# A vision tower on eight cores: key-by-key products written into PSUM banks ahead of the first maxima, the position table spread over three banks, and the last expert stage given two banks for half of its up-projection

## The chip, the cores and the metric

The kernel is one program on the 8 cores of one Trainium2 chip (cores 0 to 3 are one die, 4 to 7 the other). Cores share no PSUM or SBUF and, in the stages that the change touches, exchange nothing: each works on its own part of the two images. The metric is the device time of an execution in microseconds (us), that of the slowest of the eight cores.

## The reference

Two images (2 x 64 x 64 x 64, float32) go through five blocks, each but the first added to its input:

```
h = involution(x)                                   # 3x3, weights made per position: conv, batch norm, relu, conv
h = h + attention(layernorm(h), beta)               # per image: softmax(Q K^T / 8 + bias) V
h = h + experts_gelu(layernorm(h))                  # one shared and 8 private experts, top 2
h = h + linear_attention(layernorm(h))              # causal, decay 0.99
h = h + ffn_block(layernorm(h))                     # causal attention in 4 heads, then 8 SwiGLU experts, top 2

# attention: the bias depends only on the distance of two tokens
bias = sum over n of beta[n] * cos(2 pi |i - j| / T[n])
# the experts of the last block
v    = rmsnorm(x, ln2_w);  probs = softmax(v @ router_w.T);  weights = top 2 of 8, normalised
out  = sum over e of weights[:, e] * ((silu(v @ w1[e].T) * (v @ w3[e].T)) @ w2[e].T)
return x + out
```

## The kernel before

The program is a row of stages on each core, each stage a block of code for each engine with semaphores between them; at a stage's end all engines meet. The order inside a stage is a list of steps written out by hand; every engine walks the same list and does its part of each step, so a step's place in the list sets its place in the queue of each engine.

**First stage** (`first_steps` and `first_stages`, from L83). PE makes the involution in four bands by products with shift matrices ("sum" steps: L244 to L253 into `inv_acc_ps`), DVE makes the tap products and adds the result to H ("gather", L417). Layer norm, the transposes ("flip", L263), keys (L899), queries (L903) and values of the first attention are begun in the same stage. The "spread" steps make the position bias table: four quarters of 436 columns, each one f32 product on PE (`spread_out`, L885; one product is two records in the trace) and one copy to SBUF on ACT (`keep`, L891). Quarters 0 and 1 go to the bank `y_ps[1]`, quarters 2 and 3 to `tap_ps[0]`. Each quarter after the first waits for the copy of the quarter before:

```
if i == 0:
    pe.wait_ge(self.spread_step, 4)
else:
    pe.wait_ge(self.spread_ready, i)
```

The stage's last steps are the first eight of the score maxima ("max": PE multiplies 128 queries by 1024 keys, L949, two products of half the array's rows that run side by side for each half of the bank pair; DVE adds the bias and takes the maximum, L955) and "queries" 0 to 3, in which POOL makes the low half of the split queries of a block of 512 (`low_queries`, L972). `q_whole` has two slots, so ACT, which writes it, waits for POOL from block 2 on. DVE casts the identity to two types (L448, L449) at its end.

**First attention** (`attention0_stage`). 8 more maxima for block 0 ("later maxima", in five bank pairs), then "turn" (PE transposes the negated maxima, L1048; ACT copies them to the row of `Q_extra`), then 16 exp steps a block: PE makes scores (L1059, L1060), ACT takes exp (L1101), PE multiplies the result by V (L1073), while the maxima of the next block run in between. POOL adds the value bias to H at the start.

**Middle.** Expert stage 0 (`moe_stage` with `gated=False`), linear attention, second attention.

**Root-mean-square norm** (`split_norm_stage`, tiles named `rms_`). For each of two groups of tiles: ACT squares, DVE reduces and scales (L493, L495), ACT takes the square root (L517), DVE the reciprocal and two products and a cast (L498 to L506), POOL the low half, PE transposes, ACT copies out.

**Last expert stage** (`moe_stage` with `gated=True`). Eleven units of the eight experts' hidden columns (8 x 170 columns in pieces of 128). "up" (n, 0) and (n, 1) are the two halves of SwiGLU, each in its own bank pair (`up[0]`, `up[1]`); ACT takes silu of the first (L2191), DVE multiplies by the second (L2266). The gating runs on DVE beside the first units, with an Exp on ACT (L2166); "turn" transposes the gates (L2122), they go through DRAM and come back, spread over all partitions, into five `gate_wide` buffers. "gate" (n) multiplies unit n by its gates (L2034), three units behind "up"; "down" (n) multiplies by the second weights (L2142), four units behind. At the end PE transposes the sum (L2151), DVE adds it to H (L2283), POOL adds the residual (L2219) and SP stores.

## Time and profile before

| | us |
|---|---|
| three runs | 924.7, 848.83, 901.51 |
| their median | 901.51 |
| the profiled execution, its own time | 851.66 |
| its span (core 6, first to last instruction) | 849.7 |
| spans of cores 0 to 7 | 846.7, 844.3, 840.1, 849.5, 844.6, 847.5, 849.7, 841.8 |
| granted PE clock of cores 0 to 7, mean | 0.911, 0.924, 0.921, 0.921, 0.918, 0.917, 0.915, 0.918 |
| PE busy on core 6 | 735.4 (87%) |
| DVE, ACT, POOL busy on core 6 | 518.2 (61%), 391.0 (46%), 204.5 (24%) |

The durations below come from the profiled execution, on core 6, the slowest of its eight. A time in the trace is measured from the start of that core's span. The granted clock is a share of PE's full 2.4 GHz: 1.00 is 2.4 GHz, 0.50 is 1.2 GHz.

### The profile page before, as it was taken

The numbers are of one execution on the slowest core, as the hardware profiler recorded it, in microseconds if no ns is written. First come the engines' busy times: TensorE is split into PE (matmuls) and PEld (weight loads), VectorE is DVE, ScalarE is ACT, GpSimd is POOL, SyncE is SP. The second block draws the span as 40 slices with busy tenths as digits, with TensorE's granted clock in tenths as the row PEclk, the third lists the DMA queues.
The fourth block names the chain that finished last, engine by engine and source line by source line (L and its number), as shares of the span: only waits on it lengthen the run. The fifth ranks groups of instructions, "written<-read, shape, count | busy, mean of one in ns | idle before, by whom it ended". The sixth has DMA issues, their size and how long they took to land. (4 is left out here: it accounts for less than half of the span.)

```text
span 849.7 us, 10434 instructions; the slowest of 8 cores (840.1 to 849.7 us)
## 1 busy us (share of the span) xinstructions
PE 735.4 (87%) x3894; PEld 273.6 (32%) x3894; DVE 518.2 (61%) x932; ACT 391.0 (46%) x487; POOL 204.5 (24%) x239
## 2 busy tenths in 40 slices
PE   5784699999999999996899999499667999997575
PEld 2330133333333333332222222187453333322111
DVE  3958555656666565313669685535879999701555
ACT  2155245354453544555655556013334546596421
POOL 4725300302101010013925032132458101010100
PEclk9986599999999999998999999869857999999588
DMA  6000300000000000005533416050000000000062
GB/s 152 3 1 3 84 1 1 1 1 0 1 1 1 1 0 4 1 4 126 201 89 113 151 51 198 0 116 1 0 1 1 1 1 2 1 1 2 5 219 66
DMA packets 15146, 34.12 MB, mean 40 GB/s; under 512 B 5485, under 2 KB 7922, under 8 KB 14663
## 3 DMA queue, kind: packets, MB, share of 16 engines
q1 hardware_dynamic: 15096, 33.45, 13.7%
q8 instruction: 31, 0.51, 0.3%
q14 instruction: 19, 0.16, 0.1%
HBM read 32.55 MB, written 0.43 MB: 39 GB/s over the span
## 5 line engine op out<-in xcount | busy, mean ns | idle before, releaser
L955 DVE CUSTOM_DVE_ANT_0 at_with_bias<-at_max_ps,at_spread 128x1024 bf16<-128x1024 f32 x115 | 140.8, 1225 | 94.0 <-PE at_max_ps L949 94.0
L1101 ACT ACTIVATE at_probs<-at_exp_ps 128x1024 f32<-128x1024 f32 x128 | 124.3, 1021 | 137.8 <-PE at_exp_ps L1060 137.8
L1073 PE MATMUL at_o_ps<-at_probs,at_V 128*64 128x512 f32 x512 | 124.2, 606 | 0.0
L2034 DVE TENSOR_TENSOR moe_hidden<-moe_hidden,moe_gate_wide 128x2048 f32<-128x2048 f32 (+1 forms) x43 | 88.2, 2065 | 36.1 <-DMA moe_gate_wide<-moe_gates_scratch 28.4
L1059 PE MATMUL at_exp_ps<-at_Q,at_K 128*128 128x512 f16 x256 | 99.7, 389 | 0.0
L1060 PE MATMUL at_exp_ps<-at_Q_extra,at_K_extra 97*128 97x512 f16 x256 | 99.2, 388 | 0.0
L2185 ACT ACTIVATE moe_hidden<-moe_up,moe_b 128x1024 f32<-128x1024 f32 x72 | 76.9, 1112 | 45.7 <-PE moe_up L2110 44.6
L2142 PE MATMUL moe_o_ps<-moe_hidden,moe_w 128*64 128x512 f32 x332 | 84.3, 626 | 11.4 <-DVE moe_hidden L2034 10.9
L1680 ACT ACTIVATE at_probs<-at_exp_ps 128x1024 f32<-128x1024 f32 (+1 forms) x80 | 74.2, 939 | 40.3 <-PE at_exp_ps L1640 24.2
L574 POOL TENSOR_TENSOR ln_centred<-H,ln_stats 128x256 f32<-128x256 f32 (+1 forms) x11 | 14.0, 1270 | 279.4 <-DVE ln_stats L569 279.4
L1759 DVE TENSOR_REDUCE at_mx<-at_max_ps 128x1 f32<-128x512 f32 x112 | 70.4, 683 | 3.0 <-PE at_max_ps L1618 2.4
L2108 PE MATMUL moe_up<-X,moe_w_high 128*128 128x512 f16 x188 | 61.7, 416 | 4.2 <-ACT moe_hidden L2185 2.7
L949 PE MATMUL at_max_ps<-at_K,at_Q_extra 64*128 64x512 f16 x115 | 46.4, 403 | 13.4 <-DVE at_mx L955 8.4
L1618 PE MATMUL at_max_ps<-at_KT,at_QT 128*128 128x512 f16 x144 | 50.7, 398 | 6.4 <-DVE at_mx L1756 3.5
L1635 PE MATMUL at_exp_ps<-at_QT,at_KT 128*128 128x512 f16 (+1 forms) x160 | 48.4, 363 | 1.4 <-DMA at_QT<-at_nm_turned 0.7
L1073 PEld LDWEIGHTS at_o_ps<-at_probs,at_V 128*64 128x64 f32 x512 | 31.1, 136 | 52.0 <-issue 39.2
L949 PE MATMUL at_max_ps<-at_K,at_Q 64*128 64x512 f16 x115 | 46.4, 404 | 0.0
L1653 PE MATMUL at_o_ps<-at_probs,at_V 128*32 128x256 f32 (+1 forms) x640 | 46.3, 369 | 0.0
L1059 PEld LDWEIGHTS at_exp_ps<-at_Q,at_K 128*128 128x128 f16 x256 | 25.4, 99 | 42.5 <-issue 15.3
L2142 PEld LDWEIGHTS moe_o_ps<-moe_hidden,moe_w 128*64 128x64 f32 x332 | 20.4, 139 | 57.7 <-issue 32.5
L949 PEld LDWEIGHTS at_max_ps<-at_K,at_Q_extra 64*128 64x128 f16 x115 | 10.7, 93 | 76.7 <-DVE at_mx L955 48.6
L2110 PE MATMUL moe_up<-X,moe_w_low 64*128 64x512 f16 x94 | 32.4, 407 | 1.8 <-DVE moe_hidden L2266 1.4
(323 smaller groups left out, 1013.7 us busy)
## 6 DMA issues: line engine op xcount, KB each, us to landing
moe_gate_wide<-moe_gates_scratch SPq DMA_DIRECT2D x40, 512.0 KB, 5.7
moe_whole<-moe_w_dram SPq DMA_DIRECT2D x2, 704.0 KB, 8.5
moe_whole<-moe_w_dram SPq DMA_DIRECT2D x2, 576.0 KB
moe_gate_wide<-moe_gates_scratch SPq DMA_DIRECT2D x6, 192.0 KB, 3.3
inv_rows<-x_rows_dram SPq DMA_DIRECT2D x4, 264.0 KB, 5.5
inv_chan<-x_chan_dram SPq DMA_DIRECT2D x2, 512.0 KB, 7.0
at_KT<-at_rest_dram SPq DMA_DIRECT2D x1, 1024.0 KB
moe_w<-moe_w_dram SPq DMA_DIRECT2D x1, 576.0 KB
```

Of the source, the lines that this page charges most:

```text
L949: mm = pe.matmul(bank[:, a, :], (self.Q if a else self.QX)[rows, qs], self.K[rows, ks], start=True, stop=True)
L955: return dve.tensor_tensor_reduce(self.with_bias[:, scratch, :], bank[:, :, :].rearrange("p a q -> p (a q)"), self.spread[:, start:start + ...
L1059: pe.matmul(exp_ps[n_exp % 2][:, a, :], K[:, keys], Q[:, qs], start=True, stop=False)
L1060: mm = pe.matmul(exp_ps[n_exp % 2][:, a, :], KX[0:SCORE_ROWS, keys], QX[0:SCORE_ROWS, qs], start=False, stop=True)
L1073: mm = pe.matmul(o_ps[half(a), :], V[:, tile, b, :], probs[:, n_pv % PROBS, a, :], start=(u == 0), stop=(u == UNITS - 1))
L1101: act.activation(probs[:, n % PROBS, :, :], exp_ps[n % 2][:, :, :], ACT.Exp, scale=1 / SCORE_SCALE).then_inc(exp_done, 1)
L1680: act.activation(probs[:, units % PROBS, :, :, :].rearrange("p g h q -> p (g h) q")[:, :, c0:QW], by_head(exp_ps[slot % 2][:, :, :]), ACT. ...
L1759: dve.tensor_reduce(most, max_ps[maxes % MAX_BUFS][:, :], AX.X, ALU.max).then_inc(max_read, 1)
L2034: eng.tensor_tensor(tile, tile, gate_wide[:, (m - 1) % GB, :, :].unsqueeze(1).broadcast_to([P, TPU, B, QB]), ALU.mult).then_inc(weighted, 1)
L2108: mm = pe.matmul(up[i][:, a, :], part[:, k, i, :], X[:, tokens[a]], start=i == 0, stop=i == 1)
L2142: mm = pe.matmul(o_ps[half(a), :], w2[:, k * TPU + tile, :], hid[:, n % HB, tile, a, :], start=gated and k == 0, stop=(k + 1) * TPU == HT ...
L2185: act.activation(hid[:, n % HB, i, :, :], up[i][:, :, :], ACT.Gelu, bias=b1[:, 2 * k + i:2 * k + i + 1], scale=1 / UP_SCALE).then_inc(hid_ ...
```

## The change

1. **Spread.** Quarters 0 to 3 go to `y_ps[1]`, `tap_ps[0]`, `wt_ps[1]`, `tap_ps[0]`. Quarters 1 and 2 wait for DVE's last reads of their bank, no longer for a copy; quarter 3 waits for two copies and moves behind the first queries.
2. **Products of keys by keys** (`keep_busy`, new): 128 x 128 keys by 512 keys, into banks that the next product overwrites, so that no result is read. Two ahead of each of the eight early and the eight later maxima, eight ahead of the first turn, two ahead of the first exp: 42 in all.
3. **Casts of the identity** move from DVE's end to POOL's "weights" step.
4. **Low queries** of blocks 2 and 3 move from POOL's list in the first stage to POOL's start of the attention stage. `q_whole` gets a slot for each block, so ACT no longer waits for it.
5. **Exp's table** is asked for at ACT's start of the attention stage by a one-column Exp.
6. **Root-mean-square norm**: POOL raises to the power -0.5 in place of ACT's square root and DVE's reciprocal; DVE does the reductions of both groups first.
7. **Last expert stage**: the second half of "up" goes by turns to `up[1]` and to `logits_ps`; "gate" and "down" come 6 and 7 units behind "up" in place of 3 and 4; POOL adds the residual to H at its start in place of the end.

```diff
 first_steps
-    steps += [("taps", fourth, 1), ("spread", 0, 0), ("sum", fourth, 0), ("spread", 1, 0), ("spread", 2, 0), ("sum", fourth, 1)]
-    steps += [("weights", 0, 0), ("scale", 0, 0), ("gather", third, 0), ("variance", 1, 0), ("flip", 0, 0), ("spread", 3, 0)]
+    steps += [("taps", fourth, 1), ("sum", fourth, 0), ("spread", 0, 0), ("spread", 1, 0), ("sum", fourth, 1)]
+    steps += [("weights", 0, 0), ("scale", 0, 0), ("gather", third, 0), ("variance", 1, 0), ("flip", 0, 0), ("spread", 2, 0)]
 first_stages
-        spread_ps, max_pairs = (y_ps[1], y_ps[1], tap_ps[0], tap_ps[0]), (tap_pair, acc_pair)
+        spread_ps, max_pairs = (y_ps[1], tap_ps[0], wt_ps[1], tap_ps[0]), (tap_pair, acc_pair)
...
-                        if g == 2:
-                            pe.wait_ge(v_sum_ready[0], BANDS)
+                        if g in (1, 2):
+                            pe.wait_ge(v_sum_ready[g - 1], BANDS)
+                        elif g == 3:
+                            pe.wait_ge(given.spread_ready, 2)
                         given.spread_out(pe, g, spread_ps[g])
...
+                        if g < 2:
+                            given.low_queries(pool, g)
 split_norm_stage, POOL
+                for g in range(NG):
+                    pool.wait_ge(var_ready, g + 1)
+                    pool.tensor_tensor(stat(1, g), stat(0, g), power[:, :], ALU.pow).then_inc(sd_ready, 1)
 split_norm_stage, ACT
-                for g in range(NG):
-                    act.wait_ge(var_ready, g + 1)
-                    act.activation(stat(1, g), stat(0, g), ACT.Sqrt).then_inc(sd_ready, 1)
 Attention0Setup
+    def keep_busy(self, pe, bank, times):
+
+        for _ in range(times):
+            pe.matmul(bank, self.K[:, 0:P], self.K[:, 0:QB], start=True, stop=True)
+
     def early_scores(self, pe, n, bank):
+        for a in range(2):
+            self.keep_busy(pe, bank[:, a, :], 1)
         self.scores(pe, 0, n // 2, n % 2 * 2, bank).then_inc(self.early_mm, 1)
 attention0_stage, PE
+                        if n_max < LATER_MAXIMA:
+                            for a in range(2):
+                                given.keep_busy(pe, max_bank(n_max)[:, a, :], 1)
                         given.scores(pe, g, s, cp, max_bank(n_max)).then_inc(max_mm, 1)
...
+                        if g == 0:
+                            given.keep_busy(pe, o_ps[:, :], 8)
                         pe.wait_ge(nm_ready, g + 1)
...
+                        if n_exp == 0:
+                            given.keep_busy(pe, o_ps[:, :], 2)
                         if u == 0:
                             pe.wait_ge(nm_rows, g + 1)
+                            pe.wait_ge(given.q_low_ready, B * (g % NQ + 1))
 attention0_stage, ACT and POOL
+                act.activation(first_exp[:, :], bv[:, 0:1], ACT.Exp).then_inc(first_exp_done, 1)
...
+                for g in range(2, NQ):
+                    given.low_queries(pool, g)
 moe_stage
-    EARLY, GB = (3, 5) if gated else (1, 4)
+    EARLY, GB, LAG = (3, 5, 6) if gated else (1, 4, 3)
+        second = [up[1], logits_ps] if gated else [up[1]]
...
-                        if n and gated:
-                            pe.wait_ge(hid_ready if i else act_done, n)
+                        if gated and i:
+                            if n >= 2:
+                                pe.wait_ge(hid_ready, n - 1)
+                            elif n:
+                                pe.wait_ge(logits_in, B)
+                        elif gated:
+                            if n:
+                                pe.wait_ge(act_done, n)
...
+                if residual is not None:
+                    pool.tensor_tensor(H[:, :, :], H[:, :, :], residual[:, :, :], ALU.add).then_inc(residual_in, 1)
-                    if step == "fin" and gated:
-                        add_residual(n)
```

Some order shows only in the built program. On PE in the first stage, around the last band's sums (L244 to L253) and the spread (L885 before, L891 after), the difference reads:

```order
 L253 MATMUL inv_acc_ps<-inv_g_sum,ident 128x512
-L885 MATMUL inv_y_ps<-at_spread_k,at_spread_p 128x436
 L244 MATMUL inv_acc_ps<-inv_v_last,inv_shifts 128x512
 L246 MATMUL inv_acc_ps<-inv_v_sum,inv_shifts 128x512
-L885 MATMUL inv_y_ps<-at_spread_k,at_spread_p 128x436
-L885 MATMUL inv_tap_ps<-at_spread_k,at_spread_p 128x436
+L891 MATMUL inv_y_ps<-at_spread_k,at_spread_p 128x436
+L891 MATMUL inv_tap_ps<-at_spread_k,at_spread_p 128x436
 L249 MATMUL inv_acc_ps<-inv_v_last,inv_shifts 128x512
 L251 MATMUL inv_acc_ps<-inv_v_sum,inv_shifts 128x512
 L253 MATMUL inv_acc_ps<-inv_g_sum,ident 128x512
```

Quarter 0 has moved behind the first two sums, quarter 1 to another bank right behind it, and quarter 2 out of this piece, behind the first flip.

On PE in the attention stage, from the last later maximum to the first exp, before:

```order
L949 MATMUL at0_max_ps<-at0_K,at0_Q_extra 128x512
L949 MATMUL at0_max_ps<-at0_K,at0_Q 128x512
L1048 MATMUL at0_fin_ps<-identh,at0_nm 32x128 x4
L949 MATMUL at0_max_ps<-at0_K,at0_Q_extra 128x512
L949 MATMUL at0_max_ps<-at0_K,at0_Q 128x512
L1059 MATMUL at0_exp_ps0<-at0_Q,at0_K 128x512
```

and after:

```order
L953 MATMUL at0_max_ps<-at0_K,at0_Q_extra 128x512
L953 MATMUL at0_max_ps<-at0_K,at0_Q 128x512
L965 MATMUL at0_o_ps<-at0_K 128x512 x8
L1066 MATMUL at0_fin_ps<-identh,at0_nm 32x128 x4
L953 MATMUL at0_max_ps<-at0_K,at0_Q_extra 128x512
L953 MATMUL at0_max_ps<-at0_K,at0_Q 128x512
L965 MATMUL at0_o_ps<-at0_K 128x512 x2
L1080 MATMUL at0_exp_ps0<-at0_Q,at0_K 128x512
```

The eight added products (L965) stand between the first maximum of block 1 and the turn of block 0's maxima, two more between the next maximum and the first exp.

On DVE in the last expert stage, from the end of the gating, where L2266 (L2297 after) is a unit's product of halves and L2034 (L2064) its product with the gates, before:

```order
L2026 TENSOR_TENSOR moe_gate<-moe_g_p,moe_g_oh 128x8x8
L2266 TENSOR_TENSOR moe_hidden<-moe_act_out,moe_up 128x1024 x3
L2034 TENSOR_TENSOR moe_hidden<-moe_hidden,moe_gate_wide 128x1024
L2266 TENSOR_TENSOR moe_hidden<-moe_act_out,moe_up 128x1024
L2034 TENSOR_TENSOR moe_hidden<-moe_hidden,moe_gate_wide 128x1024
```

and after:

```order
L2056 TENSOR_TENSOR moe_gate<-moe_g_p,moe_g_oh 128x8x8
L2297 TENSOR_TENSOR moe_hidden<-moe_act_out,moe_logits_ps 128x1024
L2297 TENSOR_TENSOR moe_hidden<-moe_act_out,moe_up 128x1024
L2297 TENSOR_TENSOR moe_hidden<-moe_act_out,moe_logits_ps 128x1024
L2297 TENSOR_TENSOR moe_hidden<-moe_act_out,moe_up 128x1024
L2297 TENSOR_TENSOR moe_hidden<-moe_act_out,moe_logits_ps 128x1024
L2297 TENSOR_TENSOR moe_hidden<-moe_act_out,moe_up 128x1024
L2064 TENSOR_TENSOR moe_hidden<-moe_hidden,moe_gate_wide 128x1024
L2297 TENSOR_TENSOR moe_hidden<-moe_act_out,moe_logits_ps 128x1024
L2064 TENSOR_TENSOR moe_hidden<-moe_hidden,moe_gate_wide 128x1024
```

Six units' products stand ahead of the first product with gates in place of three (unit 0's stands further up in both), and the second halves come by turns from two banks. The last seven products with gates then follow each other with no unit's product between them; before there were four.

## Rows read from the trace of the kernel before

**Rows 1.** Cores: span and mean granted clock, core 6.

```profile
core 6: 849.7 us, clock 0.915
```

**Rows 2.** Windows of core 6: start:end, length, busy by engine, PEclk, DMA, GB/s.

```profile
39.40:49.70 10.30, 9.58 (x14) 3.73 (x14) 2.02 (x5) 1.17 (x3) 0.32 (x1) 0.50 0.01 2
...
104.30:385.00 280.70, 279.70 (x1332) 94.40 (x1328) 152.26 (x291) 132.80 (x146) 28.09 (x43) 1.00 0.01 1
783.50:807.40 23.90, 12.28 (x54) 3.66 (x54) 11.56 (x37) 10.38 (x16) 2.29 (x3) 0.50 0.02 5
```

**Rows 3.** Timeline, first stage: start, length, engine, line, operation [idle before <-releaser].

```profile
32.68 0.99 PE L885 MATMUL inv_y_ps<-at_spread_k,at_spread_p 4*128 4x436 f32 x2
...
37.78 0.68 DVE L413 TENSOR_TENSOR inv_v_sum<-inv_wt_ps,inv_v_tmp 128x512 f32<-128x512 f32 x1
...
38.83 0.52 ACT L891 ACTIVATE at_spread<-inv_y_ps 128x436 f32<-128x436 f32 x1
...
39.40 1.82 PE L885 MATMUL inv_y_ps<-at_spread_k,at_spread_p 4*128 4x436 f32 x2 [3.81 <-ACT at_spread L891]
...
47.23 1.91 PE L253 MATMUL inv_acc_ps<-inv_g_sum,ident 128*128 128x512 f32 x2
...
49.18 0.69 DVE L417 TENSOR_TENSOR H<-inv_acc_ps,inv_g_last 128x512 f32<-128x512 f32 x1 [8.24 <-PE inv_acc_ps L253]
```

**Rows 4.** Timeline, end of the first stage and start of the next.

```profile
75.88 0.58 DVE L448 CAST identb<-ident 128x128 bf16<-128x128 f32 x1
...
76.45 1.15 POOL L972 TENSOR_TENSOR at_Q<-at_q_whole,at_Q 64x512 f16<-64x512 f32 x1
...
79.29 0.58 PE L949 MATMUL at_max_ps<-at_K,at_Q_extra 64*128 64x512 f16 x1 [4.95 <-PEq L73]
```

**Rows 5.** Timeline, first attention: first exp, first product with V, later exps.

```profile
91.83 0.61 PE L1059 MATMUL at_exp_ps<-at_Q,at_K 128*128 128x512 f16 x1
...
103.84 0.85 PE L1073 MATMUL at_o_ps<-at_probs,at_V 128*64 128x512 f32 x2
...
106.68 0.38 PE L1059 MATMUL at_exp_ps<-at_Q,at_K 128*128 128x512 f16 x1
...
106.90 0.38 PE L1060 MATMUL at_exp_ps<-at_Q_extra,at_K_extra 97*128 97x512 f16 x1
```

**Rows 6.** Groups by line: a maximum on DVE; the power on POOL (elsewhere). Busy, mean ns.

```profile
L955 DVE CUSTOM_DVE_ANT_0 at_with_bias<-at_max_ps,at_spread 128x1024 bf16<-128x1024 f32 x115 | 140.8, 1225 | 94.0 <-PE at_max_ps L949 94.0
...
L591 POOL TENSOR_TENSOR ln_stats<-ln_stats,ln_power 128x4 f32<-128x4 f32 x8 | 8.2, 1021 | 19.2 <-DVE ln_stats L583 19.2
```

**Rows 7.** Timeline, root-mean-square norm: square root, first group's cast, second group.

```profile
785.48 1.28 ACT L517 ACT_TABLE_LOAD   x1
...
786.77 0.21 ACT L517 ACTIVATE rms_stats<-rms_stats 128x4 f32<-128x4 f32 x1
...
788.14 0.29 DVE L506 CAST rms_parts<-rms_normed 128x256 f16<-128x256 f32 x1
...
789.69 0.42 DVE L500 TENSOR_TENSOR rms_normed<-U_own,rms_stats 128x256 f32<-128x256 f32 x1
```

**Rows 8.** Timeline, last expert stage: Exp's table, turn, products with gates, last products.

```profile
795.11 1.28 ACT L2166 ACT_TABLE_LOAD   x1
...
804.19 1.12 PE L2122 MATMUL moe_fin_ps<-ident,moe_gate 128*128 128x128 f32 x4
...
813.87 1.23 DVE L2034 TENSOR_TENSOR moe_hidden<-moe_hidden,moe_gate_wide 128x1024 f32<-128x1024 f32 x1 [3.42 <-DMA moe_gate_wide<-moe_gates_scratch]
...
835.57 4.62 DVE L2034 TENSOR_TENSOR moe_hidden<-moe_hidden,moe_gate_wide 128x1024 f32<-128x1024 f32 x4
...
836.84 5.62 PE L2142 MATMUL moe_o_ps<-moe_hidden,moe_w 128*64 128x512 f32 x16 [1.75 <-DVE moe_hidden L2034]
```

**Rows 9.** The page, DMA issues: gate rows; KB each, median us to landing.

```profile
moe_gate_wide<-moe_gates_scratch SPq DMA_DIRECT2D x40, 512.0 KB, 5.7
```

**Rows 10.** Timeline, end: the residual.

```profile
844.69 1.26 POOL L2219 TENSOR_TENSOR U_own<-U_own,H_own 128x512 f32<-128x512 f32 x1 [49.57 <-DVEq L2286]
```

More of the change, by code:

```diff
@@ L488, in _ @@
             def _(dve):
-                n = 0
                 for g in range(NG):
@@ L493, in _ @@
                     dve.tensor_reduce(stat(0, g), sq[:, g % 2, :, :], AX.X, ALU.add).then_inc(v_step, 1)
[L494 removed]
+                    dve.wait_ge(v_step, g + 1)
                     dve.tensor_scalar(stat(0, g), stat(0, g), 1.0 / C / X_SCALE ** 2, eps / X_SCALE ** 2,
                                       ALU.mult, ALU.add).then_inc(var_ready, 1)
+                n = NG
+                for g in range(NG):
                     dve.wait_ge(sd_ready, g + 1)
[L498 to L501 removed]
+                    dve.tensor_tensor(xn[:, g, :, :], rows(g), stat(1, g).unsqueeze(2).broadcast_to([P, G, C]), ALU.mult).then_inc(v_step, 1)
+                    dve.wait_ge(v_step, n + 1)
                     dve.tensor_tensor(xn[:, g, :, :], xn[:, g, :, :], gain.unsqueeze(1).broadcast_to([P, G, C]),
                                       ALU.mult).then_inc(v_step, 1)
[L504 removed]
+                    n += 2
                     dve.wait_ge(v_step, n)
@@ L924, in keep_queries @@
                                bias=self.bias[rows, 0:1]).then_inc(self.q_ready, 1)
-        if g >= 2:
-            act.wait_ge(self.q_low_ready, B * (g - 1))
-        act.activation(self.q_whole[:, g % 2, :], bank[:, :], ACT.Identity, bias=self.bias[:, 0:1]).then_inc(self.q_ready, 1)
+        act.activation(self.q_whole[:, g, :], bank[:, :], ACT.Identity, bias=self.bias[:, 0:1]).then_inc(self.q_ready, 1)
     def columns(self, b, g):
@@ L1791, with moe_steps @@
 NORM_SLOTS = {0: ("mean", "centre"), 1: ("variance", "root"), 2: ("scale",), 3: ("flip",)}
-def moe_steps(per_block, shared, early, blocks, normed):
+def moe_steps(per_block, shared, early, blocks, normed, lag):
     total = blocks * per_block
     steps = [(name, 0, 0) for name in BEFORE_LOGITS if normed] + [("logits", 0, 0)]
-    for b in range(total + 7):
+    for b in range(total + lag + 4):
         if b < total:
@@ L1812, in moe_steps @@
             steps.append(("up", b, 1))
-        n = b - 3
+        n = b - lag
         if 0 <= n < total and n % per_block >= shared:
@@ L1819, in moe_steps @@
             steps.append(("last flip", b, 0))
-        n = b - 4
+        n = b - lag - 1
         if 0 <= n < total:
@@ L1824, in moe_steps @@
                 steps.append(("out", n // per_block, 0))
-        nb, k = divmod(b - 6, per_block)
+        nb, k = divmod(b - lag - 3, per_block)
         if k == per_block - 1 and 0 <= nb < blocks:
@@ L1954, in moe_stage, with up_bank @@
         logit_banks = logits_ps[:, 0, :], logits_ps[:, 1, :]
+        second = [up[1], logits_ps] if gated else [up[1]]
+        def up_bank(n, i):
+            return second[n % len(second)] if i else up[0]
         last_before = T // SUB - 1
@@ L2107, in _ @@
                                 if part is whole:
-                                    mm = pe.matmul(up[i][:, a, :], part[:, k, i, :], X[:, tokens[a]], start=i == 0, stop=i == 1)
+                                    mm = pe.matmul(up_bank(n, i)[:, a, :], part[:, k, i, :], X[:, tokens[a]], start=i == 0, stop=i == 1)
                                 else:
-                                    mm = pe.matmul(up[i][:, a, :], part[half(a), k, i, :], high_of[a], start=i == 1, stop=i == 0)
+                                    mm = pe.matmul(up_bank(n, i)[:, a, :], part[half(a), k, i, :], high_of[a], start=i == 1, stop=i == 0)
                         mm.then_inc(up_mm, 1)
```

56 lines of the change are left out of this document (24 added, 32 removed).

## The prediction

> **What bounds the kernel now.** I read first the list of cores for the granted clock, then windows along the span of core 6, the slowest, then timelines around the places that the change touches. Core 6 has a mean clock of 0.915 [rows 1], so a part of its span ran below full clock, and the windows say which: from 104.30 to 385.00 PE is busy 279.70 of 280.70 us at a granted clock of 1.00, so 2.4 GHz; there PE's count of products is the time, and the change adds none there. The gains must come from stretches that wait, and three of them run at 0.50, that is 1.2 GHz: one of 10.30 us in the first stage, the norm and gating (23.90), and the start of the first attention [rows 2]. All sums are made against the profiled execution, 851.66 us, of which the span is 849.7 and 1.96 lies around it. The median of the three runs shown, 901.51, is 50 above it; they go from 848.83 to 924.7, so a time near my forecast is to be set beside the lowest of them.
>
> **The change part by part.**
>
> *Spread.* Before, PE stands 3.81 us ahead of quarter 1, because ACT copies quarter 0 from the same bank only at 38.83, behind its squares. From 39.40 on the clock is 0.50: a quarter takes 1.82 where quarter 0 took 0.99, and PE needs until 47.23 + 1.91 = 49.14 for two quarters and the last sums. DVE's gather waits 8.24 for them; it was ready at 49.18 - 8.24 = 40.94 [rows 2, 3]. After, no copy stands between. The last three products need DVE's sum, ready at 37.78 + 0.68 = 38.46; at full clock each is half of 1.91, so the last ends at 38.46 + 2 x 0.95 = 40.4 if the first went ahead, 41.3 if not. With 40.4 the gather starts at 40.94: **-8.2** (at worst -7.9). Quarter 3's copy, 0.52 by quarter 0's [rows 3], now stands between keys and flips on ACT; I charge it whole, **+0.5**.
>
> *Products ahead of the early maxima.* At full clock two products of 512 columns start 106.90 - 106.68 = 0.22 apart [rows 5], at half clock 0.44. Two ahead of the first maximum cost 2 x 0.22 = **+0.45**. The other seven pairs lie beside DVE's maxima of 1.23 each [rows 6]. If that cover goes (half clock: 0.88 for the two and 0.6 for the scores, 1.5 against 1.23), it costs 7 x 0.25 = 1.75.
>
> *End of the first stage.* POOL's last low queries end at 76.45 + 1.15 = 77.60 and the next stage's first product starts at 79.29, 1.69 later [rows 4]. DVE's maxima are done at 75.88, where its casts begin. With casts and low queries of blocks 2 and 3 gone, the stage ends 77.60 - 75.88 = 1.7 earlier: **-1.65**. The moved low queries (four of 1.15) run on POOL in the next stage, whose rows are wanted only two blocks of exps later. The first four parts make -8.9.
>
> *Products in the attention's start.* Here the clock was 0.50 before. Two ahead of the first maximum are 0.45 to 0.88. A maximum then takes PE 3 x 0.44 = 1.3 at half clock against DVE's 1.23, some 0.5 over eight. The eight ahead of the turn stand in PE's queue ahead of the transposes, then the copy, then the first exp: 8 x 0.22 = 1.8 to 8 x 0.44 = 3.5, less some 0.4 for which PE would have waited for the maxima anyway. In return, the first stretch from the first exp to the first product with V, 91.83 to 103.84 [rows 5], might be at full clock. Of its 12.0 us I estimate two thirds, 8.0, to be PE's, and half of that, 4.0, to be returned. Ends: -3.5 (full clock throughout, with 0.5 still paid) and +3 (half clock throughout, nothing returned). The windows at 0.50 are ones with waits in them, the one at 1.00 is without [rows 2]; on which side this stretch falls no row shows, and I take **0**, between the ends.
>
> *Norm.* Before, the first group waits for the table load and the root, 785.48 to 786.77 + 0.21 = 786.98, then a reciprocal. A power takes 1.02 [rows 6]; its input is there while the table still loads, by my estimate at 785.8, so it ends 0.15 earlier. The larger part: DVE's cast of group one ends at 788.14 + 0.29 = 788.43, the second group's product begins at 789.69 [rows 7], and the 1.26 between (reduction, scaling, root, reciprocal) are now done earlier. **-1.4**. The first load of Exp (part 5 of the change) is within the term before.
>
> The Trainium skill, page "ScalarE: Activation LUTs", section "What ACT_TABLE_LOAD costs", counts some 1.28 us for a load and 1.38 for a drain. By it the two loads that this and the next part remove would be worth 5.3 in place of 2.56, and the sum 2.7 lower. The row is against the drain: the load ends at 786.76 and the root starts at 786.77 [rows 7].
>
> *Last expert stage.* Exp's load (1.28 at 795.11 [rows 8]) is gone; I take 0.8 of it as on the path, since DVE still prepares Exp's input when it begins. The second halves have two banks, so PE no longer waits for one DVE product (1.2, as the row of 1.23) ahead of the turn. The turn comes at 804.19 - 0.8 - 1.2 = 802.2, and the gate rows, used at 813.87, are there at 811.9. DVE's 3.42 wait there is filled by three units' products that lag 6 brings ahead (3 x 1.155, from 4.62 / 4). So the first product with gates starts at about 813.2, at the end of what DVE has to do, and from there stand 11 with gates and 4 of halves: 15 x 1.155 + 0.6 for gaps = 17.9, end 831.1. Before, the end was 835.57 + 4.62 = 840.19 [rows 8]. Behind the last one stand a unit's products at full clock, 1.2, so 832.3; before 836.84 + 5.62 = 842.46. **-10**. Bounds: -11.5 (no gap, the first at 811.9 + 0.2) and -4 (the waits of before return after the first products: 18 passes of 1.155 from 813.87 would have ended at 834.7, and 5.5 more was waited).
>
> *Tail.* POOL's addition at 844.69, 1.26 long [rows 10], goes from the end to POOL's idle start: **-1.4** with its signal.
>
> Sum: -8.9 + 0 - 1.4 - 10 - 1.4 = -21.7. The time is that of the slowest of eight cores, whose spans differ by 9.6 and are not all bound by the same waits in the last stage; I give back 1.0 for it. 851.66 - 20.7 = **831.0**.
>
> **The rivals.**
>
> *Eight products at half clock.* They and the pairs stand in full on the path to the first exp and nothing is returned: +3, 834.0. For: that stretch stood at 0.50 before. Against: PE is now without gaps there.
>
> *Gate rows bound the last stage.* Five buffers; buffer n is free after product n with gates, and a refill takes 5.7 to land [rows 9], against 4 x 1.155 = 4.6 of products that DVE has meanwhile, now that seven products with gates follow each other. 1.1 exposed up to 6 times, 6.6: 838. For: the 3.42 wait was on these rows. Against: while unit products lie between, a refill has more time.
>
> *The spread doesn't hold the clock.* The gather is earlier only by the wait of 3.81 and 1.2 more, and the clock falls still: 831.0 + 5 = 836.
>
> *Slower: the clock of the dense stretch falls.* The added products use the whole array on all cores at once, ahead of the 280.70 us whose PE is full. If the granted clock there went from 1.00 to 0.90, the stretch would take 280.70 / 0.90 = 311.9, 31 more: 862. It decides from about 0.93 (280.70 / 0.93 = 301.8, +21.1, eating the whole gain). Against: 1.00 in that row [rows 2], with all eight cores at it (each has a mean above 0.91).
>
> The Trainium skill, page "TensorE: Matmul & The Clock Gate", Part 1, warns of a limiter that takes a die to 13/16 of its clock once a third core on it runs dense products. By it the stretch would be 345 and the kernel near 896; the window's 1.00 does not show it in this execution, and no row here shows what sets it off.
>
> **How the numbers follow.** Forecast 0.64, half-clock products 0.13 (834), gate rows 0.12 (838), spread 0.08 (836), slower 0.03 (862). The range: -11.5 and -3.5 at their ends would give 826, and single runs of this kernel differ by 3 (848.83 against 851.66), so 822 below; above, the gate rows' 838, and -4 in place of -10 with +0.5, 837.5, and the same scatter, 842. A measurement of this kernel can tell about 2% from no change. 2% under 851.66 is 834.6. Faster takes 0.55 of the forecast's 0.64, half of the half-clock rival (834.0 lies on the line), 0.03 of the spread's and 0.02 of the gate rows': 0.67. Slower is the dense stretch's 0.03 and 0.01 for what none of these is; 0.29 is left for within 2%.
>
> **What would show it.** In the profile after: no wait ahead of the spread's second quarter, the gather's wait below 1 us and no window at 0.50 near 40; the next stage's first product some 10 us earlier than 79.29; the start of the first attention at 1.00 or 0.50, which decides that term; no table load in the norm or the gating; in the last stage a first product with gates without a long wait on DMA, then products back to back with no DMA waits above 0.5; SP's store right behind DVE's last addition. I am wrong if the dense stretch's granted clock is below 1.00, if the gather still waits 5 or more, or if DVE stands on gate rows late in the last stage.

## The result, and the profile after

The changed kernel took 837.88 us as the median of four runs (837.21 to 931.88); the kernel before 875.92 as the median of four (848.83 to 924.7). Of the executions in which no die ran at a lower clock, the ratio is 0.986, 95% interval [0.9831, 0.9888]: 1.4% faster, some 12 us of 850. The forecast was 831.0, faster by 20.7. The profiled execution after took 837.21 (span 835.4, core 4), 14.45 less than that of before.

The table puts the terms of the forecast beside the traces, on core 6, for which they were worked out, and as the mean of all eight cores. It is made from the starts and ends of the same instructions in both traces; the parts add up to the change of the span (849.72 to 834.32 on core 6, 845.53 to 832.63 in the mean). The third row includes the first of the added pairs of products, 0.52 on core 6 and 0.68 in the mean, which the forecast counted in the row below it.

| stretch, us | forecast | core 6 | mean of 8 |
|---|---|---|---|
| start to the last gather | -8.2 | -6.99 | -7.57 |
| last gather to the last early maximum | +0.95 | +1.73 | +2.47 |
| from there to the attention stage's first scores | -1.65 | -1.80 | -1.78 |
| from there to the first product with V | 0 | +0.23 | -0.82 |
| from there to the norm | 0 | -0.25 | +1.31 |
| norm | -1.4 | -1.21 | -1.21 |
| last stage, from the norm's last copy to the last product | -10 | -6.05 | -4.12 |
| tail | -1.4 | -1.06 | -1.19 |
| sum | -21.7 | -15.40 | -12.90 |

The windows of core 6 after answer to [rows 2]; columns as there.

```profile
38.57:41.98 3.41, 3.41 (x5) 1.22 (x4) 2.04 (x4) 1.12 (x4) 1.38 (x4) 0.50 0.00 0
72.23:86.44 14.21, 11.74 (x42) 2.75 (x41) 11.02 (x20) 0.92 (x2) 10.52 (x10) 0.76 0.57 131
86.44:97.01 10.57, 7.91 (x33) 2.56 (x33) 4.93 (x8) 3.77 (x5) 6.06 (x11) 0.84 0.01 2
96.60:383.30 286.70, 282.70 (x1361) 96.20 (x1360) 154.24 (x296) 134.41 (x149) 28.82 (x44) 1.00 0.01 1
775.85:789.50 13.65, 4.59 (x32) 1.51 (x32) 6.05 (x18) 3.52 (x8) 5.73 (x7) 0.50 0.02 5
...
805.24:826.53 21.29, 16.06 (x68) 3.07 (x66) 17.55 (x16) 3.96 (x4) 0.00 (x0) 1.00 0.74 205
```

The dense stretch stays at 1.00, so the slower rival is out. Around the spread the fall has shrunk from 10.30 us to 3.41 on this core; it has not gone everywhere, for on core 0 the clock stood at 0.50 behind the gather instead, from 42.43 to 52.67. The attention's start stands at 0.76 and 0.84 where it was 0.50 on core 6, and the last stage's part from the first product with gates on is at 1.00. The timeline of core 6 around the spread answers to [rows 3]:

```profile
35.03 0.99 PE L891 MATMUL inv_y_ps<-at_spread_k,at_spread_p 4*128 4x436 f32 x2
35.87 0.89 PE L891 MATMUL inv_tap_ps<-at_spread_k,at_spread_p 4*128 4x436 f32 x2
...
38.58 1.91 PE L251 MATMUL inv_acc_ps<-inv_v_sum,inv_shifts 128*128 128x512 f32 x2
...
42.19 0.69 DVE L426 TENSOR_TENSOR H<-inv_acc_ps,inv_g_last 128x512 f32<-128x512 f32 x1 [1.55 <-PE inv_acc_ps L253]
...
43.89 1.04 POOL L367 TENSOR_TENSOR at_V<-H,inv_stats 128x512 f32<-128x512 f32 x1 [3.88 <-DVE inv_stats L436]
...
43.95 1.53 DVE L449 TENSOR_TENSOR at_V<-at_V,inv_stats 128x512 f32<-128x512 f32 x1
```

The two quarters follow each other with no wait and the gather waits 1.55 where it waited 8.24; two sums still ran at half clock (1.91), so it came at 42.19 and not at 40.94. The last two rows are a surprise, taken up below. The attention's start on core 6 answers to [rows 4, 5]:

```profile
71.71 0.59 PE L965 MATMUL at_max_ps<-at_K 128*128 128x512 f16 x2 [2.31 <-PEq L73]
...
82.93 3.58 PE L965 MATMUL at_o_ps<-at_K 128*128 128x512 f16 x8
...
87.58 0.39 PE L1080 MATMUL at_exp_ps<-at_Q,at_K 128*128 128x512 f16 x1
...
91.15 0.39 PE L953 MATMUL at_max_ps<-at_K,at_Q_extra 64*128 64x512 f16 x1 [1.33 <-DVE at_mx L959]
...
92.87 0.39 PE L953 MATMUL at_max_ps<-at_K,at_Q_extra 64*128 64x512 f16 x1 [1.33 <-DVE at_mx L959]
...
97.01 1.08 PE L1094 MATMUL at_o_ps<-at_probs,at_V 128*64 128x512 f32 x4
```

On this core the eight took 3.58, the price of half clock, and on core 3 2.81; on the other six they took 1.90, at full clock, and the turn came 12.0 to 12.5 us after the first scores in place of 14.2. Between the first exps PE waits twice 1.33 for the maximum before. The last stage answers to [rows 8, 10]:

```profile
798.95 1.02 ACT L2227 ACTIVATE moe_act_out<-moe_up 128x1024 f32<-128x1024 f32 x1 [1.02 <-PE moe_up L2146]
...
800.03 0.61 PE L2144 MATMUL moe_up<-X,moe_w_high 128*128 128x512 f16 x2 [0.37 <-ACT moe_act_out L2227]
...
800.01 1.22 DVE L2297 TENSOR_TENSOR moe_hidden<-moe_act_out,moe_up 128x1024 f32<-128x1024 f32 x1 [0.83 <-ACT moe_act_out L2227]
...
805.24 1.22 DVE L2064 TENSOR_TENSOR moe_hidden<-moe_hidden,moe_gate_wide 128x1024 f32<-128x1024 f32 x1
...
815.00 1.22 DVE L2297 TENSOR_TENSOR moe_hidden<-moe_act_out,moe_up 128x1024 f32<-128x1024 f32 x1 [0.47 <-ACT moe_act_out L2227]
816.14 5.76 DVE L2064 TENSOR_TENSOR moe_hidden<-moe_hidden,moe_gate_wide 128x1024 f32<-128x1024 f32 x5
822.91 1.23 DVE L2064 TENSOR_TENSOR moe_hidden<-moe_hidden,moe_gate_wide 128x1024 f32<-128x1024 f32 x1 [1.02 <-DMA moe_gate_wide<-moe_gates_scratch]
825.30 1.23 DVE L2064 TENSOR_TENSOR moe_hidden<-moe_hidden,moe_gate_wide 128x1024 f32<-128x1024 f32 x1 [1.16 <-DMA moe_gate_wide<-moe_gates_scratch]
...
826.58 1.55 PE L2178 MATMUL moe_o_ps<-moe_hidden,moe_w 128*64 128x512 f32 x4 [1.31 <-DVE moe_hidden L2064]
...
829.98 0.69 DVE L2314 TENSOR_TENSOR U_own<-U_own,moe_fin_ps 128x512 f32<-128x512 f32 x1 [3.45 <-PE moe_fin_ps L2187]
```

The first product with gates has no wait in front of it, as forecast. But DVE is not packed. Ahead of it the units' products come 2.05 apart: ACT takes silu (1.02), then PE may write the first half's only bank pair again, then ACT waits 1.02 for it. Behind the first product with gates DVE waits 0.82, 0.27 and 0.47 for ACT, and 1.02 and 1.16 for the refills of the gate rows. No addition by POOL stands behind DVE's last one.

### The profile page after: what moved, and what is told of

It is laid out like the page before. It is cut to its first block and busy times, and to the rows that moved or that the text cites. A ratio compares the mean times of both kernels' runs of the same rounds, so it can differ in the third digit from the quotient of the medians.

```text
span 835.4 us, 10516 instructions; the slowest of 8 cores (829.6 to 835.4 us)
## 1 busy us (share of the span) xinstructions
PE 733.3 (88%) x3936; PEld 271.3 (32%) x3936; DVE 517.6 (62%) x928; ACT 387.6 (46%) x484; POOL 204.7 (25%) x244
## 5 line engine op out<-in xcount | busy, mean ns | idle before, releaser
L2064 DVE TENSOR_TENSOR moe_hidden<-moe_hidden,moe_gate_wide 128x2048 f32<-128x2048 f32 (+1 forms) x43 | 87.6, 2053 | 38.3 <-DMA moe_gate_wide<-moe_gates_scratch 37.4
L2144 PE MATMUL moe_up<-X,moe_w_high 128*128 128x512 f16 x178 | 56.2, 401 | 5.6 <-ACT moe_act_out L2227 3.4
L953 PE MATMUL at_max_ps<-at_K,at_Q_extra 64*128 64x512 f16 x115 | 44.7, 388 | 6.2 <-DVE at_mx L959 6.2
L953 PE MATMUL at_max_ps<-at_K,at_Q 64*128 64x512 f16 x115 | 44.7, 388 | 0.0
L1081 PEld LDWEIGHTS at_exp_ps<-at_Q_extra,at_K_extra 97*128 97x128 f16 x256 | 25.3, 99 | 23.6 <-issue 0.8
```

Source lines behind the costliest of these rows:

```text
L953: mm = pe.matmul(bank[:, a, :], (self.Q if a else self.QX)[rows, qs], self.K[rows, ks], start=True, stop=True)
L1081: mm = pe.matmul(exp_ps[n_exp % 2][:, a, :], KX[0:SCORE_ROWS, keys], QX[0:SCORE_ROWS, qs], start=False, stop=True)
L2064: eng.tensor_tensor(tile, tile, gate_wide[:, (m - 1) % GB, :, :].unsqueeze(1).broadcast_to([P, TPU, B, QB]), ALU.mult).then_inc(weighted, 1)
L2144: mm = pe.matmul(up_bank(n, i)[:, a, :], part[:, k, i, :], X[:, tokens[a]], start=i == 0, stop=i == 1)
```

## The experiments

Every ratio is to runs of the kernel before on the same chip; means over the eight cores of a profiled execution are called means. A mean has scatter of its own: the last stage of the changed kernel stands, unchanged, in seven of the traces (the changed kernel, e4, e6, e7, e11, e12 and f2), and its mean there, from the norm's last copy to the last product, lies between 42.46 and 43.53, around 42.9. Two theories for what is missing in the last stage were tried first: the handshake over the first half's bank, and the refills. For the products of keys the question was whether they earn anything.

**e1_ring.** The halves of all units go round three bank pairs.

```diff
-        second = [up[1], logits_ps] if gated else [up[1]]
+        ring = [up[0], up[1], logits_ps]
-            return second[n % len(second)] if i else up[0]
+            return ring[(2 * n + i) % 3] if gated else up[i]
```

> The changed kernel, but in the last expert stage the halves of all units go round three bank pairs, so that the first half no longer waits for ScalarE to free its only pair. Theory (the handshake of TensorE and ScalarE over the first half's single bank paces a unit at 2.05 us): the units' products on VectorE come 1.2 to 1.4 apart in place of 2.05, the stage (from the last copy of the norm to the last product, about 43.4 in the changed kernel) is 3 to 4.5 us shorter, the time is 833 to 835. Rival (the refill of the gate rows bounds the stage): VectorE waits for DMA by as much more as it waits for ScalarE less, stage shorter by 0 to 1.5. Second rival (the clock): the stage changes only where its granted clock does.

Ratio 0.9837 [0.9807, 0.9867]. From the third on, the units' products came 1.56 to 1.75 apart on six cores, so the handshake was what set 2.05. The stage did not shrink as the theory had it: its mean, 42.78, lies within the scatter of the seven. On seven cores the third unit's product came 2.5 to 2.9 behind the second, where six cores of the changed kernel have 1.76. On cores 5 and 7 DVE now waits for gate rows at both ends (core 5):

```profile
807.53 1.23 DVE L2064 TENSOR_TENSOR moe_hidden<-moe_hidden,moe_gate_wide 128x1024 f32<-128x1024 f32 x1 [0.70 <-DMA moe_gate_wide<-moe_gates_scratch]
...
825.11 1.22 DVE L2064 TENSOR_TENSOR moe_hidden<-moe_hidden,moe_gate_wide 128x1024 f32<-128x1024 f32 x1 [0.92 <-DMA moe_gate_wide<-moe_gates_scratch]
...
827.01 1.23 DVE L2064 TENSOR_TENSOR moe_hidden<-moe_hidden,moe_gate_wide 128x1024 f32<-128x1024 f32 x1 [0.67 <-DMA moe_gate_wide<-moe_gates_scratch]
```

**e2_one_bank** and **e3_lag3** undo the two halves of the last stage's change, one at a time.

```diff
e2 -        second = [up[1], logits_ps] if gated else [up[1]]
e2 +        second = [up[1]]
e2 -                            if n >= 2:
e2 -                                pe.wait_ge(hid_ready, n - 1)
e2 +                            if n:
e2 +                                pe.wait_ge(hid_ready, n)
e3 -    EARLY, GB, LAG = (3, 5, 6) if gated else (1, 4, 3)
e3 +    EARLY, GB, LAG = (3, 5, 3) if gated else (1, 4, 3)
```

> The changed kernel with one bank pair for the second half again (lag of 6 kept). If the second bank is what earned the stage's gain: the turn comes 1 us later or more, the units' products come further apart than 2.05, stage 2 to 4 us longer, time 839.5 to 842. Rival (the lag alone earned it): stage within 1 us of 43.4.

> The changed kernel with the lag of before, 3, and both banks. If VectorE's total of products behind the gate rows counts: the first product with gates waits 4 to 5 us for DMA at about 9 us behind the turn, and from there 18 products of 1.155 give an end 0 to 2 us later than in the changed kernel, time 837.5 to 840. Rival (the lag is what earned the gain): stage 4 us longer or more, 842.

One bank: 0.9855 [0.9832, 0.9879], last stage 45.80 in the mean, turn 1.4 later behind the norm. Lag 3: 0.9884 [0.9837, 0.993], 45.93, from the first to the last product with gates 25.68 where lag 6 has 20.88; the stage is 2.7 longer, between the 0 to 2 of the theory and the 4 of the rival. So undoing one part alone costs some 2.6 of the stage; both together made 4.12 (47.39 before, 43.27 after), so what they earn overlaps. The lag's share shows in the clock, too. From the first to the last product with gates, core 0 of e3_lag3 reads:

```profile
804.05:830.44 26.39, 22.92 (x86) 4.60 (x88) 21.04 (x18) 6.14 (x6) 0.00 (x0) 0.83 0.56 183
```

and the kernel before, core 6 and core 2:

```profile
813.87:840.20 26.33, 22.98 (x86) 4.66 (x88) 21.04 (x18) 6.14 (x6) 0.00 (x0) 0.83 0.58 187
...
808.07:831.67 23.60, 20.27 (x88) 4.27 (x88) 21.04 (x18) 6.14 (x6) 0.00 (x0) 1.00 0.75 206
```

Core 6, on which the forecast was worked out, had 2.7 us there from a fallen clock; core 2 ran the same instructions at 1.00. With lag 6, in the changed kernel and in e2_one_bank, no core fell below 1.00 in this stretch.

**e4_no_products.** keep_busy makes no product.

> The changed kernel without any product of keys by keys. Theory (they pay for themselves and no more): the first maximum comes 0.5 to 1 us earlier behind the gather, the stretch from the attention stage's first product to its first product with V is 23 to 25 us against 23.2, at a granted clock of 0.50 up to about 10 us later than now; time 836.5 to 839.5. Rival (they hold the clock and earn 3 us or more): 841 or more. Second rival (they only cost): 835 or less.

Ratio 0.9811 [0.9786, 0.9837], against 0.986 with them. The first theory's numbers held. From the last gather to PE's scores for the first early maximum it took 14.74 in place of 15.43. From the attention's first scores to the first product with V it took 23.91 in place of 23.20, and to the 23.20 the first pair's 0.7 must be added, since it stands ahead of the scores. Two windows of core 0 show why, the first up to the turn, the second from there to the first product with V. In the first, the higher clock has nothing to gain, for DVE is busy for 9.59 of 10.60 us, mostly with the maxima:

```profile
74.01:84.61 10.60, 5.03 (x18) 0.94 (x18) 9.59 (x18) 1.45 (x2) 9.44 (x8) 0.50 0.42 89
84.61:97.60 12.99, 9.53 (x32) 2.89 (x30) 6.16 (x10) 3.88 (x5) 7.34 (x13) 0.66 0.31 71
```

and with the products, the changed kernel's core 0:

```profile
71.53:83.53 12.00, 8.83 (x42) 2.36 (x41) 10.82 (x20) 0.92 (x2) 9.21 (x7) 1.00 0.56 117
83.53:94.08 10.55, 7.88 (x33) 2.56 (x33) 4.93 (x8) 3.77 (x5) 7.32 (x13) 0.84 0.14 45
```

1.4 was lost ahead of the turn and 2.4 won behind it (2.1 and 2.8 in the mean), and 0.7 was paid for the pairs in each of the two stages: nothing is left.

**e5_ring_rows.** e1_ring with `EARLY, GB, LAG = (3, 8, 7)`.

> e1_ring (three bank pairs by turns) with eight buffers for the gate rows in place of five and a lag of 7 in place of 6. Theory (with the handshake gone, the gate rows are the next wait): VectorE's waits for DMA at the end (0.92 and 0.67 in e1_ring) go, the first product with gates has one unit's product more ahead of it; stage from the norm's last copy to the last product 41 to 41.8 us against 42.8 in e1_ring and 43.3 in the changed kernel; time 835 to 836.5. Rival (the rows' transfers are bound by their bytes, more buffers move them earlier all at once): the first products with gates wait longer for DMA, stage 42.5 to 43.5.

0.9836 [0.9818, 0.9853]; stage 43.60. The waits for rows went, but the stage didn't shrink: the lag of 7 brought a third wait, for one of the eight hidden slots, which PE's second products free. It is 4.21 on every core (core 5: this one, a second of 1.28 and one of 1.65):

```profile
812.74 1.22 DVE L2297 TENSOR_TENSOR moe_hidden<-moe_act_out,moe_logits_ps 128x1024 f32<-128x1024 f32 x1 [1.28 <-PE moe_o_ps L2178]
```

**e6_eight_earlier.** The eight ahead of the first maximum of block 1, for which PE waits anyway.

```diff
+                        if n_max == LATER_MAXIMA:
+                            given.keep_busy(pe, o_ps[:, :], 8)
...
-                        if g == 0:
-                            given.keep_busy(pe, o_ps[:, :], 8)
```

> The changed kernel with the eight products ahead of the first maximum of block 1, where TensorE waits for VectorE, in place of behind it ahead of the turn. Theory (where they stand they are on the path, not that they are made): from the attention stage's first product to the first turn 10.9 to 11.6 us against 12.7, from the first exp to the first product with V 9.3 as now, so 1 to 1.5 us less up to the first product with V; time 836 to 837. Rival (their place does not matter, the clock does): stretch up to the first product with V within 0.4 us of 23.2.

0.9869 [0.9853, 0.9885]. My theory fell. The turn came 2.3 earlier (10.32 in the mean), yet from there to the first product with V it took 13.30 in place of 10.54, so 23.62 in all. With the eight moved, the clock behind the turn was lower on every core, 0.68 to 0.74 in place of 0.83 or 0.84 (core 0):

```profile
72.60:82.86 10.26, 8.90 (x41) 2.35 (x41) 9.59 (x18) 0.92 (x2) 9.23 (x7) 1.00 0.49 110
82.86:95.82 12.96, 9.38 (x33) 3.02 (x33) 6.16 (x10) 3.88 (x5) 7.33 (x13) 0.74 0.25 58
```

**e7_old_spread.** The quarters in the places, banks and waits of before.

> The changed kernel with the spread's quarters in the places and banks of before. If the spread is what the first stage gained: the last gather at 48.5 in place of 41.3, then only 13 to 14 us to the first early maximum in place of 15.4, so first maximum 4 to 6 us later, time 841.5 to 844. Rival (the clock's fall only moves, and takes the gain back later in the stage): first maximum within 2 us, time 837 to 839.5.

0.9933 [0.9906, 0.9959], the mean span 7.2 longer. PE waits 4.02 and 0.72 for the copies again and the gather 7.73 (core 0). The spread is the largest part, and it is not taken back.

**e8_root_back.** The norm of before, and with it Exp's load in the gating.

> The changed kernel with the norm of before (square root on ScalarE, reciprocal and the old order on VectorE), which also brings Exp's table load back into the gating. Expected: norm 8.2 us in place of 7.0, from its last copy to the gates' turn 0.5 to 1 us more than 10.5 for the load; together 1.7 to 2.2, time 839 to 840. Rival (the table load in the gating lies beside VectorE's work): 1.2 in all.

0.985 [0.9828, 0.9871]. Norm 8.21 against 7.00; to the turn 10.70 against 10.46. The sum, 1.45, is nearer to the rival: of the 1.28 of the load only 0.24 shows on the path. The Trainium skill, page "ScalarE: Activation LUTs", section "What ACT_TABLE_LOAD costs", counts about 2.66 us a switch; a kernel with both switches back is here 1.45 slower in these stretches, less than one.

**e9_ring_rows_lag6, e10_ring_rows_lag8.** Both without products of keys, with the ring and eight row buffers; the first with lag 6, the second with lag 8 and eleven hidden slots.

> No products of keys by keys, and in the last stage three bank pairs by turns, eight buffers for the gate rows and the changed kernel's lag of 6 (e5_ring_rows with the lag that does not make a unit's product wait for the eight hidden slots). Theory (ScalarE's handshake, then the gate rows, then the slots were the waits): no waits of VectorE for DMA or for the second products, stage 41.2 to 41.8 us against 43.3 in the changed kernel; time 833.5 to 835. Rival (whatever is taken away, the pace of TensorE's own work for a unit, about 2 us, sets the end): stage 42.3 to 43.

> As e9_ring_rows_lag6 with a lag of 8 and eleven hidden slots, so that VectorE makes nine units' products ahead of the first with gates and no product waits for a slot. Theory: first product with gates about 12.5 us behind the turn, then 13 passes of 1.155 with under 1 us of waits, stage 40 to 41.5. Rival (TensorE's second products, 1.08 a unit, then stand in a row behind, or the clock falls while it waits): the last products end 2 us or more behind the last product with gates, stage 42 or more.

0.9808 [0.9789, 0.9827] and 0.9824 [0.9777, 0.9871]; stage 41.39 and 41.50. The theory of e9 held only in part. The wait for slots is gone, but with lag 6 DVE still waits for gate rows on five cores, 0.61 to 2.12 behind the first product with gates; the stage is 40.32 to 43.78 there, and 39.36 to 40.05 on the three cores without such a wait. With lag 8 the products with gates are packed but for one wait of 0.83 (15.75 on five cores), yet the first comes 13.40 behind the turn: what DVE does ahead of it has the pace of ACT and PE, mostly 1.5 to 1.8 a unit. The stage is 1.8 to 1.9 shorter than in the changed kernel's trace. But f1 and f3 below, which have e9's last stage, read 41.97 and 42.31, so the gain is rather 1.0 (a mean of 41.9 for the three against 42.9 for the seven). In time it does not show: e4, which differs from e9 by the last stage alone, has 0.9811.

**e11_no_pairs.** Only the eight and the two.

> The changed kernel without the pairs ahead of the sixteen maxima, with the eight ahead of the turn and the two ahead of the first exp kept. Theory (the pairs bring the clock up, the eight hold it): granted clock 0.50 up to the turn, the eight take 3.4 us in place of 1.8, from the attention stage's first product to the first with V 24 to 25.5 us; time 838 to 839.5. Rival (the eight alone do it): 22 to 23; time 836 to 837.

0.9844 [0.9805, 0.9884]. Half clock up to the turn on every core, 14.13 to it, and 24.15 to the first product with V: the theory's numbers.

**e12_fill_exps.** Five more products ahead of each of the two maxima for which PE waits 1.33.

```diff
+                        if n_max - LATER_MAXIMA in (3, 4):
+                            given.keep_busy(pe, o_ps[:, :], 5)
```

> The changed kernel with five more products of keys by keys ahead of each of the two maxima of block 1 for which TensorE waits 1.33 us between the first exps. Theory (the half-clock stretch of 3.41 us that is left behind the first exp comes from those waits): no or less half clock up to the first product with V, 7.8 to 8.4 us from the first exp to it in place of 9.33; time 836 to 837. Rival (the added work delays as much as it saves): 9 to 9.6.

0.9814 [0.9787, 0.9841]. From the first exp to the first product with V 7.79 on every core in place of 9.33. On core 0 the five fit in the wait, and the window from the turn on is at 1.00:

```profile
89.33 1.25 PE L965 MATMUL at_o_ps<-at_K 128*128 128x512 f16 x5
```

```profile
86.01:94.94 8.93, 8.63 (x44) 3.03 (x43) 4.93 (x8) 3.62 (x5) 6.92 (x13) 1.00 0.16 52
```

**f1_fill_and_ring.** e12's products and e9's last stage together.

> The changed kernel with the ten added products of e12_fill_exps and the last stage of e9_ring_rows_lag6 (three bank pairs, eight row buffers, lag of 6). If the two gains are separate: 1.1 us less up to the first product with V (22.1 against 23.2), last stage 41.4 against 43.3, mean span 829.5 to 830, time 832 to 834, faster than either kernel. Rival (each core's last stage takes the gain back by where its clock stands): last stage 42.5 to 43.5, time 835 to 836.

0.9796 [0.9771, 0.982], 833.77: below the changed kernel's 0.986 [0.9831, 0.9888], but not apart from e12's 0.9814 [0.9787, 0.9841]. From the first scores to the first product with V it took 21.33, the last stage 41.97: both stretches are shorter in one kernel.

**f2_casts_back** and **f3_casts_late.** The casts of the identity at DVE's end again in the changed kernel; and, in f1_fill_and_ring, at the end of POOL's list.

```diff
f3, POOL, "weights"
-                        pool.wait_ge(ident_in, 16)
-                        pool.tensor_copy(identb[:, :], ident[:, :]).then_inc(ident_cast, 1)
-                        pool.tensor_copy(identh[:, :], ident[:, :]).then_inc(ident_cast, 1)
f3, POOL, behind all steps: the same three lines
```

> The changed kernel with the casts of the identity at VectorE's end of the first stage again. If the casts on GpSimd delay the norm behind them: 14.8 us from the last gather to the first early maximum in place of 15.4. Rival (they lie beside other work, the rest is the clock's phase on each core): 15.2 to 15.6. In both the stage ends 0.6 to 0.8 us later, for the casts follow the last maximum; time 837.5 to 839.

> f1_fill_and_ring with the casts of the identity at the end of GpSimd's list in the first stage. If their place ahead of the centring is what let GpSimd begin before VectorE: VectorE's product 0.69 and GpSimd's centring 1.58, 13.1 to 13.5 us from the last gather to the first early maximum on most cores in place of 15.4, and the stage ends 2.0 us earlier; mean span 827 to 828.5, time 830 to 832.5. Rival (it is that VectorE has no casts at its end, or chance): 1.53 and 1.04, 15 us, time as f1_fill_and_ring.

From the last gather to PE's scores for the first early maximum f2 has a mean of 13.42 (13.15 on seven cores) against 15.43, f3 13.15 on all eight against 15.46 in f1. The casts did it, and by their place. In the kernel before, DVE's product of the norm and POOL's centring start together, and DVE has the short time:

```profile
50.94 0.69 DVE L440 TENSOR_TENSOR at_V<-at_V,inv_stats 128x512 f32<-128x512 f32 x1
...
50.94 1.59 POOL L363 TENSOR_TENSOR at_V<-H,inv_stats 128x512 f32<-128x512 f32 x1 [11.22 <-DVE inv_stats L427]
```

In the changed kernel POOL starts 0.06 before DVE, and DVE takes 1.53 (43.89 and 43.95, above). In f3 (core 0) it is again as before; POOL's row holds two centrings:

```profile
43.95 0.69 DVE L449 TENSOR_TENSOR at_V<-at_V,inv_stats 128x512 f32<-128x512 f32 x1
...
43.96 2.73 POOL L367 TENSOR_TENSOR at_V<-H,inv_stats 128x512 f32<-128x512 f32 x2 [4.27 <-DVE inv_stats L436]
```

DVE's time is the same on all eight cores of all seventeen traces: 1.53 or 1.54 in the fourteen with the casts ahead of the centring, 0.69 in the three without. The Trainium skill, page "SBUF — State Buffer", section "SBUF: two separate sides", says that VectorE with two SBUF inputs and GpSimd take a shared pair of ports as a lock, which whoever starts first holds for its whole instruction; the trace agrees that the first to start decides, with 0.06 us between 0.69 and 1.53, though waiting for the whole of GpSimd's 1.04 would make 0.98 + 0.69 = 1.67, 0.14 more than measured. DVE's 0.84 is not all of the 2.0; why the rest goes with it is not shown: in the changed kernel the clock falls in that stretch as well (core 0, from the gather to the first early maximum), in f3 it does not:

```profile
39.11:55.79 16.68, 13.72 (x32) 5.68 (x30) 11.58 (x24) 11.14 (x20) 2.46 (x3) 0.69 0.01 1
```

```profile
42.20:55.35 13.15, 9.77 (x33) 3.96 (x32) 10.61 (x23) 10.62 (x19) 3.01 (x3) 0.99 0.01 2
```

Little of the 2.0 is left further on: in f2 the first product with V comes 1.2 earlier in the mean (94.46 against 95.69), since the end of the stage took 0.4 more and the attention's start 0.7. In time f2 has no ratio; the faster two of its four runs took 837.32 and 839.6, no less than the changed kernel. f3 is 0.9802 [0.9785, 0.9818], no faster than f1: its stage is 2.3 shorter up to the first maximum, but the attention's start took 22.77 in the mean against 21.33, since on more cores the clock was at half when it began (13.59 to the turn against 12.40). The forecast for it, 830 to 832.5, missed its median of 833.94 by 1.4.

## Why the prediction was right and wrong

**Right.** The spread (7.57 of 8.2; e7 shows it alone), the stage's end, the norm, the tail, and the attention's start at about nothing, which e4 shows as a price and a return of equal size. The dense stretch kept its clock. But the forecast gave 0.67 to faster by over 2%, and the measured 1.4% falls in the 0.29 that it left for within 2%.

**Wrong: "15 x 1.155 + 0.6 for gaps".** The step that failed is this one, in the last stage's -10: it sets the passes back to back, as if DVE alone paced them. On core 6 the passes from the first product with gates to the end of the last took 21.29, not 17.9: 15 of them are 17.3, and of the rest 1.56 are waits for ACT and 2.18 for gate rows. On all eight cores the waits for ACT are 1.56 and those for rows 1.34 to 2.58. The 1.56 is PE's pace. While products of units and with gates alternate, PE makes both halves of one unit and the second products of another without a gap, 2.62 from 807.53 to 810.15 on core 6, where two passes of DVE take 2.31:

```profile
807.53 0.60 PE L2144 MATMUL moe_up<-X,moe_w_high 128*128 128x512 f16 x2
...
809.14 1.08 PE L2178 MATMUL moe_o_ps<-moe_hidden,moe_w 128*64 128x512 f32 x4
810.15 0.60 PE L2144 MATMUL moe_up<-X,moe_w_high 128*128 128x512 f16 x2
```

It stays at 1.56 on all eight cores of e9, where the halves go round three bank pairs. The handshake over the first half's single bank, which I had not seen either, paces the units ahead of the first product with gates (e1). The refills I had named as a rival and priced at 6.6; they took 2.18. That the time, 837.88, is the 838 of that rival is chance, for it is the sum of several misses. With the ring, eight row buffers and lag 6 (e9) the passes take 18.92 or 18.93 on the three cores that wait for no rows, so 17.9 was reached nowhere with this lag. Exp's load, of which I took 0.8 as on the path, was worth 0.24 (e8).

**Wrong: the core.** The -10 was worked out from core 6, whose last stage (49.52) was near the longest of eight (43.52 to 50.02). Against core 2, the shortest, 2.7 of the difference come from the clock that fell between the products with gates, and 2.1 from gate rows that came later behind the turn. The fall was no oddity of core 6: DVE's wait for PE is 2.77 there on four other cores too, less on two, and only core 2, at a clock of 1.00, has none. What the lag removes is that fall, and core 2 gained nothing: 43.52 before, 44.32 after. The mean is -4.12. The 1.0 that I gave back for the slowest of eight was on core 6's own sum about right (-15.40 there, -14.3 from slowest to slowest), but it could not mend the term.

**Wrong: "casts gone".** I counted the move of the casts as DVE's gain and nothing on POOL, though the order showed them ahead of the centring. They cost 2.0 to 2.3 up to the first early maximum (f2, f3). The forecast's +0.95 for this stretch was 2.47 in the mean.

**Open.** The changed kernel is 1.31 longer in the mean between the first product with V and the norm. Of this 1.08 lies in expert stage 0 (161.68 to 162.76). Single cores lie between 395.98 and 402.70 from the end of the first attention to the norm after, and 396.07 and 399.21 before, so one pair of traces cannot tell it from scatter. But in all sixteen traces with the change, whatever their edits, the mean of the whole stretch is above the 679.27 of before, by 0.1 to 2.4. A loss is likelier than chance, and its cause is open.

## What to carry to other kernels

Size a term on all cores, not on the slowest: its excess may be a clock that fell there, which the change removes or not. When a wait is filled, ask what paces the work that fills it: the engine that feeds it, or a single bank that two engines hand to and fro. Before a stage is called 1 us shorter, look at its scatter in all traces that leave it alone. An instruction moved to an idle engine is not free if it stands ahead of one that runs beside another engine's: look at both engines' durations at that place.

## What the runs showed of the hardware

Filler products raised the granted clock here (1.00 where it was 0.50 up to the turn on core 0) and still earned nothing where VectorE sets the pace (e4); they earned where TensorE would stand still just ahead of dense work (e12: 1.5 us for ten). Eight products made 2.9 us earlier, counted from the stage's first scores, left the clock lower behind the turn (e6: 0.74 in place of 0.84 on core 0). A product of two SBUF operands on VectorE took 0.69 or 1.53 us depending on whether GpSimd's had begun 0.06 us before it, and GpSimd's then 1.59 or 1.04.
